# Wider moving operands and eight unused products at the start of a two-layer graph attention kernel

**Profiler page.** How to read it: one execution, slowest core, us unless ns; L and a number is a source line. 1 busy time by engine, 2 the same in 40 slices (tenths; PEclk the granted TensorE clock), 3 DMA queues, 4 the chain that set the end, 5 groups by cost and what they waited for, 6 DMA issues and landing times.

```text
span 600.3 us, 16397 instructions
## 1 busy us (share of the span) xinstructions
PE 546.1 (91%) x6474; PEld 490.9 (82%) x6474; DVE 541.8 (90%) x928; ACT 474.8 (79%) x639; POOL 22.2 (4%) x20
## 2 busy tenths in 40 slices
PE   5979999999999999999638699999999999999994
PEld 5648888888888888888527689989888988989994
DVE  3699999999898989898899999999899989999892
ACT  0669994959595959553397889999999999999960
POOL 1200001010101010010000000000000000000000
PEclk9988999999999999999757889999999999999998
DMA  8976398989798989898208878886779588881000
GB/s 269 312 253 204 109 343 273 308 276 319 265 318 271 317 279 314 277 310 322 74 2 294 310 276 282 284 312 221 273 260 337 173 308 291 277 316 44 3 20 20
DMA packets 64204, 145.84 MB, mean 243 GB/s; under 512 B 5592, under 2 KB 13464, under 8 KB 64152
## 3 DMA queue, kind: packets, MB, share of 16 engines
q1 hardware_dynamic: 59416, 142.72, 68.8%
q10 hardware_dynamic: 4736, 2.36, 1.5%
HBM read 142.94 MB, written 2.13 MB: 242 GB/s over the span
## 4 chain that ended last, share of the span: by engine, by line
PE 65%; issue 13%; DVE 11%; ACT 9%; DMA 1%; DVEq 0%; SPq 0%; ACTq 0%
PE banks L426 37%; PE banks L397 23%; ACT sign L260 9%; DVE mask L377 3%; PE banks L1418 2%; DVE featT L346 1%; PE banks L1423 1%; DMA featT<-in_inlayer2T 1%; DVE edge L306 1%; PE banks L775 1%; DVE vals L1319 1%; PE banks L392 1%; DVE x L517 0%; DVE acc L745 0%; DVE xy L753 0%
## 5 line engine op out<-in xcount | busy, mean ns | idle before, releaser
L397 PE MATMUL banks<-xy,mask 128*128 128x130 f16 x4096 | 257.5, 223 | 14.8 <-DVE mask L377 7.5
L397 PEld LDWEIGHTS banks<-xy,mask 128*128 128x128 fp8e4 x4096 | 242.9, 98 | 22.4 <-issue 17.6
L260 ACT ACTIVATE sign<-edge,nfc 128x1024 int8<-128x1024 f32 x243 | 254.7, 1136 | 0.0
L426 PE MATMUL banks<-xy,mask 128*128 128x258 f16 x2048 | 232.6, 275 | 4.5 <-DVE mask L324 4.3
L426 PEld LDWEIGHTS banks<-xy,mask 128*128 128x128 fp8e4 x2048 | 200.3, 98 | 35.8 <-issue 5.0
L236 ACT ACTIVATE sign<-f1bc,nfc 128x512 int8 (+1 forms) x256 | 160.6, 719 | 0.2 <-issue 0.2
L306 DVE TENSOR_SCALAR edge<-raw 128x2048 int8<-128x2048 int32 x64 | 77.9, 1220 | 0.1
L455 ACT ACTIVATE tb<-banks,uvcur 128x258 f32<-128x258 f32 x32 | 15.2, 474 | 57.7 <-PE banks L426 57.7
L316 DVE TENSOR_TENSOR mask<-edge,sign 128x512 int32<-128x512 int32 x64 | 43.5, 679 | 1.9 <-ACT sign L236 0.8
L373 DVE TENSOR_TENSOR mask<-f1bc,sign 128x1024 int32<-128x1024 int32 x32 | 39.1, 1221 | 6.7 <-ACT sign L260 5.9
L324 DVE TENSOR_TENSOR mask<-edge,mask 128x512 int32<-128x512 int32 x64 | 43.7, 683 | 0.1
(11 more groups left out here) (140 smaller groups left out, 312.9 us busy)
## 6 DMA issues: line engine op xcount, KB each, us to landing
raw<-in_adjT SPq DMA_DIRECT2D x128, 1024.0 KB, 5.3
edge<-f_rows SPq DMA_DIRECT2D x8, 512.0 KB, 6.8
x<-in_x ACTq DMA_DIRECT2D x4, 512.0 KB, 12.3
featT<-in_inlayer2T SPq DMA_DIRECT2D x4, 512.0 KB, 7.9
result<-x SPq DMA_DIRECT2D x3, 512.0 KB, 3.8
result<-x SPq DMA_DIRECT2D x2, 256.0 KB, 2.6
mask<-in_W ACTq DMA_DIRECT2D x2, 64.0 KB, 6.8
mask<-in_W SPq DMA_DIRECT2D x1, 64.0 KB, 1.9
```

The source lines that it names most:

```text
L260: last = nc.scalar.activation(sign1(g)[:, j * WB:(j + 1) * WB], f1row[:, hh, :], ACT.Sign, bias=nfc[:, G * g + j, 2 + hh:3 + hh], scale=-1.0)
L397: mm = nc.tensor.matmul(bank[k][:, 130 * kind:130 * kind + 130], mask1(g, kind)[:, c], v[:, G * g + j, hh, kind, :, :], start=False, stop= ...
L426: mm = nc.tensor.matmul(sums(L, k, 0)[kind], mask_of(L, g, kind, 0)[:, c], v[:, t, 0, kind, :, :], start=begin, stop=end)
```

**Old kernel.**

| what | value |
|---|---|
| time, median of 3 | 600.62 us (600.41 to 601.68) |
| profiled execution: its own time | 602.11 us |
| profiled execution: span | 600.3 us |
| mean granted clock of TensorE | 0.961 |
| TensorE matmuls busy | 546.1 us (91% of the span) |
| VectorE busy | 541.8 us (90%) |
| ScalarE busy | 474.8 us (79%) |
| chain that ended last, by engine | PE 65%, issue 13%, DVE 11%, ACT 9%, DMA 1% |

**Computes.**

```python
def _L0_gnn_ref(inlayer, inlayer2, adj_mat, W, b, w1, b1, w2, b2):
    h = inlayer2 @ W.T + b
    f1 = h @ w1 + b1
    f2 = h @ w2 + b2
    logits = f1[:, None] + f2[None, :]
    bias_mat = NEG_BIG * (1.0 - (adj_mat > 0).astype(jnp.float32))
    coefs = jax.nn.softmax(jax.nn.leaky_relu(logits, LEAKY_SLOPE) + bias_mat, axis=-1)
    vals = coefs @ inlayer
    return vals
...
h = jnp.maximum(_layernorm(x, axis=-1), 0.0)
x = x + _L0_gnn_ref(h, L0_gnn_inlayer2, adj, ...)
h = jnp.maximum(_layernorm(x, axis=-1), 0.0)
x = x + _L1_gnn_ref(h, adj, ...)
```

**Modification.** The f1/f2 products of the first layer (`L0` in the code) read their two columns 64 times over, so that each product streams 128 columns; the output of product t fills 128 columns from column 2t on, and the next product writes over all but the first two of them. In front of them stand eight bfloat16 products of a constant tile with itself, 512 columns each, into a bank (7) that nothing reads before it is written again.

```diff
+WARM = 8
...
             nc.tensor.matmul(bank[0][:, 0:2], W, w12[:, :], start=True, stop=True).then_inc(pv_mm, 1)
             pe.wait_ge(pv_ready, 1)
+            for _ in range(WARM):
+                nc.tensor.matmul(bank[7][:, :].rearrange("p (n c) -> p n c", c=P), tiny[:, :],
+                                 tiny[:, :].unsqueeze(1).broadcast_to([P, 4, P]), start=True, stop=True)
             for t in range(T):
                 if t % 8 == 0:
                     pe.wait_ge(feat_in[t // 8], 16)
                 if t == T // 2:
                     pe.wait_ge(bb_ready, 1)
                     nc.tensor.matmul(bank[1][:, 0:2], bb[:, 0, :], w12[:, :], start=True, stop=True).then_inc(pv_mm, 1)
-                mm = nc.tensor.matmul(bank[2][:, 2 * t:2 * t + 2], featT[:, t * P:(t + 1) * P], pv[:, 0:2],
-                                      start=True, stop=True)
+                mm = nc.tensor.matmul(bank[2][:, 2 * t:2 * t + P].rearrange("p (n c) -> p n c", c=2), featT[:, t * P:(t + 1) * P],
+                                      pv[:, 0:2].unsqueeze(1).broadcast_to([P, P // 2, 2]), start=True, stop=True)
             mm.then_inc(fcol_mm, 1)
```

**After the run.** The kernel needs nearly the same time, 0.39% less.

The kernel takes 598.27 us, where it took 600.88 us before in executions taken in turn: a ratio of 0.9961 (95% interval 0.9951 to 0.9971), 0.4% or, by the ratio, 2.4 us faster. The 16 executions after reach from 596.39 to 600.45 us, those before from 600.11 to 601.92: eight of these at 600.1 to 600.6, eight at 601.1 to 601.9. The profiled one of the changed kernel took 598.29 us, with a span of 596.5 us.

The account below looks back on a forecast made before the run. TensorE and VectorE were taken to alternate until the first mask product at 42.68 us, then TensorE almost alone to bound the kernel. VectorE's regained waits, 0.8, 1.9, 0.2 and 0.4 us, sum to 3.3 us, giving 597.3 us, range 594.6 to 600.0.

Parts of the forecast that it names:

- The clock column reads 1.00, and yet TensorE is at the lower level: Before the first mask product: 512-column passes at 0.93 against 0.45 us taken as the lower clock level until about 31 us.
- The long products delay the f1/f2 products by about 2 us, which is won back before 21 us: TensorE's start: eight added products, 3.5 us from near 6.3 us, push back the 64 passes; 0.11 us passes recover it.
- The clock rises by 10 to 14 us: TensorE's start: added products and wide passes raise the clock by then, so a pass takes about 0.11 us.
- Of TensorE's 7 us VectorE gets only its waits back, 3.3 us: Before the first mask product: statistics hold VectorE until about 21.3 us, so only its waits return, 3.3 us of 7.
- the sum: VectorE's returned waits: 0.8 us for f1/f2 columns, about 1.9 for the maximum, about 0.2 and 0.4 more; 3.3 us.
- the last two: Last two VectorE waits counted ahead of the first mask product: about 0.2 and 0.4 us to be regained.
- The first mask product moves as a whole, and the rest is behind TensorE: From 42.68 us: adjacency tiles are there by then, the chain behind is almost TensorE alone, so the earlier start reaches the end.
- the 2.9 us of low clock under the first 64 mask products: First 64 mask products: 2.9 us lost to a low clock may be won or stay; none of it counted.
- The strongest way to the other side: Before the f1/f2 columns: clock low until after 21 us, 2 us delay stands in full, 602.4 us; slower was given 0.11.

**Why the prediction was right, and which of its terms were off.**

**The outcome and its cause.** The kernel became 0.4% faster, 598.3 us after 600.9, against a forecast of 597.3 us with a range of 594.6 to 600.0. The cause is the clock of TensorE ahead of the first mask product. Before, its passes of the f1/f2 products took 0.22 us each and the 512-column passes of the first two f1 chunks 0.94 us; with the change they took 0.12 and 0.47 us. That took TensorE out of VectorE's way: VectorE's waits for the f1/f2 columns (0.8 us) and for the maximum (2.3 us) vanished, and the first mask product moved from 42.7 to 38.2 us. With the 128-column f1/f2 products alone, without the eight added products, the ratio to the kernel before was 0.9973 (0.9961 to 0.9986); with the eight added products alone and two-column f1/f2 products it was 1.0002 (0.9984 to 1.0019). So it is the wider f1/f2 products that carry the change; what the added ones give beside them is not established (0.9961 for both together, 0.9951 to 0.9971).

**Was it the clock, or the shape of the products?** The clock. With sixteen long products in front of the old two-column ones, the same narrow pass took 0.11 us while the granted clock read 1.00, and 0.21 us after it had fallen to 0.50 at 16 us, although TensorE was never idle. The Trainium skill, TensorE: Matmul & The Clock Gate, Part 1, says that the throttled state is the default and that activity releases it. The slow passes at the start of every trace here agree with the first; as to the second, in the kernel before TensorE worked without a gap for some 17 us (7.65 to 24.5 us in the quicker of two traced executions) before the clock rose. The same part of the Trainium skill says that the moment of the rise differs from run to run of one kernel; the two traced executions of the kernel before agree, with about 31 and about 24.5 us.

**The clock column reads 1.00, and yet TensorE is at the lower level.** Right. The column read 1.00 from the start, while passes of 512 columns took 0.94 us (3.76/4; the prediction had 0.93, and no term hangs on it); 0.45 to 0.47 us for the same pass is the high level. The Trainium skill, TensorE: Matmul & The Clock Gate, Part 1, warns in its caveats on the clock events that they are not to be trusted one by one on this chip; here the pace of equal instructions told the level that the column did not.

**The long products delay the f1/f2 products by about 2 us, which is won back before 21 us.** Right. They ran from 6.6 to 10.0 us, 0.45 us each (0.44 forecast), and the f1/f2 products began at 10.0 instead of 7.75 us. They ended at 17.7 us, some 3 us before VectorE had its statistics.

**The clock rises by 10 to 14 us.** Right for the whole change (soon after 10 us) and for the 128-column products alone (a little before 14 us). The long products alone showed no rise in either of the two executions that were traced.

**Of TensorE's 7 us VectorE gets only its waits back, 3.3 us.** The mechanism is right, the sum was too small for the pair of traces. Between them the waits gave 0.8 us for the columns, 2.3 for the maximum (1.9 forecast), 0.2 and 0.4 for the last two, and 0.4 for the factors that ScalarE makes, which the sum had left out, less 0.3 for the wait in front of `nmr`: 3.9 us by the unrounded rows. Another 0.6 us came because VectorE's statistics ended at 20.6 instead of 21.1 us, for which no cause was looked for. Together that is the 4.5 us by which the first mask product moved.

**The first mask product moves as a whole, and the rest is behind TensorE.** Off by 0.6 us: of 4.5 us at the first mask product 3.9 were left at the last of layer 0. The path that the prediction did not have runs through ScalarE. The changed kernel's clock falls to the low level at 24.4 us, behind a gap in which TensorE waits 2.5 us for VectorE, and stays there until about 31 us. That makes the sums of the features late (they end at 35.9 us), ScalarE waits 0.44 us for them, and its later work for the first block comes 0.5 to 0.6 us later than with the gap filled. With ten more long products in that gap the clock stayed up, the sums ended at 33.8 us, ScalarE did not wait, and the last mask product of layer 0 started at 274.6 instead of 275.2 us, though the first stood at the same place (38.15 and 38.20 us). In all ten traces the last mask product of layer 0 starts 239.0 to 239.2 us behind ScalarE's second copy of `xy`, the operand of the mask products, which follows its copy of the sums. That fits with nothing of the 2.9 us of low clock under the first 64 mask products being won: how fast those products ran did not set the length of the layer.

**What made the gain 2.4 us and not 3.3.** The term that was mis-sized is the time that the low clock costs before. The sum took waits that were read in an execution of 602.11 us from a median of 600.62 us; that execution was 1.2 us slower than the median of its kernel, as its clock rose only at about 31 us. In a second execution of the kernel before (600.50 us) the clock rose at about 24.5 us, VectorE's wait for the maximum was 1.8 us, the waits for the factors and for the f1 chunk were not there, and the first mask product stood at 41.0 us. From 41.0 to 38.2 us is 2.8 us, less the 0.6 us lost in layer 0 2.2: about what the ratio shows. The sixteen times before lie half at 600.1 to 600.6 and half at 601.1 to 601.9 us, one traced execution near each half; that the halves differ by the moment of the rise is not shown. That the forecast came within 1 us of the result is in part luck: the sum had too little at the first mask product (3.3 us where this pair of traces shows 4.5), nothing for the 0.6 us lost behind it, and waits from a slower execution than most, and these errors offset each other. What the slower half of the changed kernel's executions (up to 600.5 us) look like was not traced; one candidate is the stage between the layers, which took 31.2 us in both of its traces and 33.1 us, in an execution of 599.8 us, with the gap filled.

**The strongest way to the other side** (the clock stays low and the delay of 2 us stands in full, 602.4 us) is what the two traced executions with the long products alone did: 603.5 us each, with 2.8 and 2.9 us of waiting for the columns. Seven of that program's twelve times behind the ratio were 599.2 to 600.7 us, and none of these was traced. With the f1/f2 products widened as well, none of the sixteen times was above 600.5 us.

**Could the wait have been removed in another way?** Not by the one change of order that was tried. With the maximum put before the first two f1 chunks in the old kernel, VectorE's wait for it fell from 2.3 to 0.3 us, but its wait for the factors rose from 0.4 to 3.3 us and the ratio was 1.0028 (1.0017 to 1.0039).

**Did the fall of the clock from 24.4 to 31 us cost anything?** About 0.6 us at the end of layer 0, as said above, and nothing at the first mask product. In the time of the kernel that could not be told: with the ten more long products the ratio was 0.9958 (0.9944 to 0.9972) beside 0.9961.

**What to carry to other kernels.**

Compare the pace of equal instructions early and late in a trace before believing the clock column: a ratio of two shows a stage at the low clock. A wider moving operand cost nothing here: at the low level 11 passes fell into 2 us with two columns and with 128, and under the wide ones the clock rose by 14 us instead of 24.5 or 31. But what this is worth is set by the waits of the engine behind TensorE, not by TensorE's own time (TensorE had the first two chunks done at 19.6 instead of 25.6 us, and 2.4 us were gained). An engine that is off the path can still hold another one: the low clock behind TensorE's gap made ScalarE wait 0.4 us, and layer 0 ended 0.6 us later. Read a stage whose clock can rise at different moments from more than one execution: the two traces of the kernel before differ by 1.7 us at the first mask product.

**What the runs showed of the hardware.**

- The clock fell while TensorE was busy without a gap: with two-column float32 passes from 11.3 us on it dropped from 1.00 to 0.50 at 16 us.
- Eight long products, 3.6 us of streaming, followed by narrow ones gave two groups of times 3 us apart (599.2 to 600.7 and 602.7 to 603.8 us) in one and the same program; the two traced executions, both of the slower group, show no rise at all.
- Between the last mask product of one layer and the first of the next, 30.4 to 33.1 us passed in the ten traces of this case, and 5 to 6 us into that stage TensorE stood still for 1.9 to 3.1 us. In three traces the granted clock stayed at 1.00 for the first 17 us of the stage, and it took 30.4 to 30.5 us. In six the clock read 0.50 for some 3 us behind the gap, and the stage took 31.1 to 31.5 us. In the one with the longest gap (3.1 us) it read 0.50 from 282 to 288 us, and the stage took 33.1 us. It is a second place where executions of one kernel can differ; no run changed it, so the clock as the cause of the difference is not shown.
